# Gate broadcast of a normalise-convolve-gate kernel: each matmul contracts over 64 rows, in another order

### Which function is being tuned?

```python
def cosine_attention(x):                       # f: (B, C, N)
    colsum = f.sum(axis=2)
    score = einsum('bcn,bc->bn', f, colsum)
    return score / max(norm(score, axis=1), 1e-12)
# x: (16, 64, 256, 256) f32
v  = group_norm(x, G=32)
s  = cosine_attention(v)
y  = einsum('bchw,oc->bohw', v, pw_w) + pw_b
s_ = cosine_attention(y)
raise_sp  = softmax(s_ - s, axis=0)            # over the 16 images
att_score = sigmoid(s_ * (1 + raise_sp))[:, None]
out = x + y * att_score
```

### Which lines change?

The four gate matmuls of a pair are issued for quarters 0, 2, 1, 3 instead of 0, 1, 2, 3, and each contracts over 64 partitions instead of 128: quarters 0 and 1 over partitions 0 to 63, quarters 2 and 3 over 64 to 127. The rows left out hold zeros in the selection matrix for that quarter. The columns, the output regions, the waits and the semaphores stay as they were.

```diff
                         at_least(pe, gated, i * (SLOTS * PAIRS) + n - 1)
-                        for j in range(QUADS):
-                            last = nc.tensor.matmul(gate_ps[n % 2][:, j * PART:(j + 1) * PART], select[:, j, p, :],
-                                                    gate_rows[:, u % 2, :], start=True, stop=True)
+                        for j in (0, 2, 1, 3):
+                            rows = slice(j // 2 * 2 * QUAD, (j // 2 + 1) * 2 * QUAD)
+                            last = nc.tensor.matmul(gate_ps[n % 2][:, j * PART:(j + 1) * PART], select[rows, j, p, :],
+                                                    gate_rows[rows, u % 2, :], start=True, stop=True)
                         last.then_inc(gate_spread, 1)
```

### What did one profiled run look like?

How to read it: one execution, slowest core, us unless ns; L and a number is a source line. 1 busy time by engine, 2 the same in 40 slices (tenths; PEclk the granted TensorE clock), 3 DMA queues, 4 the chain that set the end, 5 groups by cost and what they waited for, 6 DMA issues and landing times.

```text
span 2136.2 us, 58158 instructions
## 1 busy us (share of the span) xinstructions
PE 1919.1 (90%) x23628; PEld 1161.6 (54%) x23628; DVE 1893.8 (89%) x1920; ACT 875.8 (41%) x1467; POOL 620.1 (29%) x733
## 2 busy tenths in 40 slices
PE   5777777777778889999999999999999999999997
PEld 5676766766777534444444444444444444444443
DVE  6787877878788599999999999999999999999998
ACT  0110100101101255555555555555555555555554
POOL 6666756667566111111111111111111111111100
PEclk9999999999999899999999999999999999999999
DMA  9999999999999399999999999999999999999985
GB/s 373 398 393 392 399 376 387 383 389 396 376 388 362 133 333 375 337 387 380 391 384 382 389 382 392 378 386 383 380 386 394 384 381 386 384 380 389 383 341 216
DMA packets 209145, 791.99 MB, mean 371 GB/s; under 512 B 16256, under 2 KB 16256, under 8 KB 208896
## 3 DMA queue, kind: packets, MB, share of 16 engines
q0 software_dynamic: 134400, 503.36, 63.5%
q1 hardware_dynamic: 74624, 286.77, 33.1%
HBM read 521.63 MB, written 268.44 MB: 370 GB/s over the span
## 4 chain that ended last, share of the span: by engine, by line
PE 48%; DVE 20%; DMA 15%; issue 10%; POOL 5%; ACT 2%; DVEq 1%; ACTq 0%; POOLq 0%
PE banks L561 26%; PE banks L574 10%; DMA tiles_in<-in_x,run_of_row 10%; DVE turned_or_y L962 7%; PE banks L593 7%; DVE turned_or_y L748 6%; DVE piece_x L968 5%; DMA turned_or_y<-in_x,run_of_row 4%; PE banks L408 4%; POOL tiles_in L346 4%; ACT turned_or_y L702 2%; POOL turned_or_y L346 1%; DVE turned_or_y L946 1%; PE banks L472 1%; DVE turned_or_y L939 1%
## 5 line engine op out<-in xcount | busy, mean ns | idle before, releaser
L561 PE MATMUL banks<-piece_x,conv_w 128*128 128x512 f32 x2024 | 967.2, 600 | 0.9 <-ACT turned_or_y L702 0.9
L702 ACT ACTIVATE turned_or_y<-banks,conv_b 128x512 f32<-128x512 f32 x1024 | 704.0, 688 | 501.7 <-PE banks L561 488.7
L408 PE MATMUL banks<-turned_or_y 128*64 128x65 f32 x15360 | 522.0, 228 | 172.5 <-DVE turned_or_y L748 130.3
L962 DVE TENSOR_TENSOR turned_or_y<-turned_or_y,banks 128x1024 f32<-128x1024 f32 x512 | 614.5, 1211 | 55.0 <-ACT turned_or_y L702 54.8
L968 DVE TENSOR_TENSOR piece_x<-turned_or_y,piece_x 128x1024 f32<-128x1024 f32 x506 | 610.4, 1217 | 0.0
L408 PEld LDWEIGHTS banks<-turned_or_y 128*64 128x64 f32 x15360 | 489.3, 142 | 209.6 <-DVE turned_or_y L748 142.6
L748 DVE STREAM_TRANSPOSE turned_or_y<-tiles_in 128x2048 f32<-128x2048 f32 x180 | 415.2, 2309 | 127.5 <-DMA tiles_in<-in_x,run_of_row 74.2
L364 POOL DMA_DIRECT2D piece_x<-in_x x237 | 166.4, 702 | 1180.2 <-DMA out<-piece_x 1143.3
L561 PEld LDWEIGHTS banks<-piece_x,conv_w 128*128 128x128 f32 x2024 | 343.6, 190 | 299.4 <-issue 176.0
L346 POOL DMA_INDIRECT tiles_in<-in_x,run_of_row x360 | 337.4, 937 | 198.0 <-DVE turned_or_y L748 133.1
L593 PEld LDWEIGHTS banks<-turned_or_y,grams_or_select 128*128 128x128 f16 x2048 | 194.5, 98 | 346.4 <-issue 247.9
(11 more groups left out here) (106 smaller groups left out, 283.2 us busy)
## 6 DMA issues: line engine op xcount, KB each, us to landing
out<-piece_x SPq DMA_DIRECT2D x253, 1024.0 KB, 9.1
piece_x<-in_x POOLq DMA_DIRECT2D x237, 1024.0 KB, 9.7
piece_x<-in_x SPq DMA_DIRECT2D x8, 2048.0 KB, 14.9
tiles_in<-in_x,run_of_row POOLq DMA_INDIRECT x360
tiles_in<-in_x POOLq DMA_DIRECT2D x3, 1024.0 KB, 8.5
out<-tiles_in SPq DMA_DIRECT2D x3, 1024.0 KB, 8.3
turned_or_y<-in_x,run_of_row POOLq DMA_INDIRECT x120
grams_or_select<-in_select SPq DMA_DIRECT2D x1, 1024.0 KB, 9.4
```

Source lines behind the costliest of these rows:

```text
L408: done = nc.tensor.matmul(gram_ps[h][d * C:(d + 1) * C, :], block[:, 0:C], block, start=first and j == 0, stop=last and j == BLOCKS // 2 - ...
L561: nc.tensor.matmul(y_ps[k], conv_w[:, p, :], x_of(i, u, p)[:, k * BANK:(k + 1) * BANK], start=True, stop=True).then_inc(conv_done, 1)
L702: nc.scalar.activation(y_sb[:, n % Y_SLOTS, k * BANK:(k + 1) * BANK], y_ps[k], ACT.Identity, bias=conv_b[:, p:p + 1], scale=1.0).then_inc( ...
L962: tt(y_sb[:, n % Y_SLOTS, :], y_sb[:, n % Y_SLOTS, :], gate_ps[n % 2], ALU.mult).then_inc(gated, 1)
```

### How fast was the old version?

| what | value |
|---|---|
| time, median of three runs (lowest to highest) | 2139.61 us (2137.49 to 2141.33) |
| the profiled execution's own time | 2137.92 us |
| its span in the trace | 2136.2 us |
| TensorE matmuls busy | 1919.1 us, 90% of the span |
| VectorE busy | 1893.8 us, 89% |
| ScalarE busy | 875.8 us, 41% |
| DMA, mean over the span | 371 GB/s |
| chain that ended last | PE 48%, DVE 20%, DMA 15%, issue 10%, POOL 5%, ACT 2% |

### What did the forecast say?

TensorE and VectorE were taken to bound each second-pass piece in turn; two gate groups saving 0.22 us each give 0.44 us a piece, 27 us over some 62 pieces, cut to 24 for partial overlap: 2115 us, range 2085 to 2158.

### Did it help?

Run time stayed within half a per cent, down by 0.44%.

| | before | changed |
|---|---|---|
| time, median of five runs (lowest to highest) | 2139.34 us (2137.49 to 2141.33) | 2129.63 us (2125.69 to 2136.68) |
| ratio to before, 95% interval | | 0.9956 (0.9935 to 0.9978) |
| the profiled execution's own time, and its span | 2137.92, 2136.2 us | 2125.69, 2124.0 us |
| chain that ended last, share of PE, of DVE | 48%, 20% | 66%, 10% |

The kernel became 0.44% faster, 9.7 us by the medians. The execution that was profiled is the fastest of the five. The granted TensorE clock was 1.00 from 1000 to 1800 us in both traces, the upper of its two levels.

The account below looks back on a forecast made before the run.

Parts of the forecast that it names:

- The two halves of the array overlap: Second-pass gate matmuls: upper and lower rows work side by side, as the scores' separate columns do (1449 us occupy 229.3).
- The limit that the forecast feared: Gate group: four weight loads of 98 ns in a row would take 0.39 us, leaving almost nothing to gain.
- A group falls from 0.44 to 0.22 us: Second pass: with overlapping row halves, a gate group of four matmuls drops from 0.44 to about 0.22 us.
- Everything else stays as it was: Second pass: the sum counted only 0.44 us a piece saved in two gate groups, with no added time elsewhere.
- strongest way to a slower time: Whole/half-array changes stop early weight loads: without overlap, 0.19 us more in six pairs a piece, 2190 us; slower 0.21.
- VectorE sets the pace in the other six pairs: Second pass, outside the scores stretch: VectorE hardly pauses, so the saving in the other six gate groups is lost.
- Only two groups a piece are worth anything, 27 us at full overlap: Two gate groups on the chain save about 0.22 us each, 0.44 us a piece, 27 us over some 62 pieces.

### Why was the prediction wrong in size?

The direction and the range held (2115 us forecast, 2085 to 2158; 2129.63 measured), but the gain was 9.7 us where 24 were forecast. The second pass works through 64 pieces, each of eight pairs of images. For each pair TensorE makes a convolution and then a gate group of four matmuls, and behind the first two groups of a piece the scores of the next piece.

- **The two halves of the array overlap: right.** The forecast took it from the scores, which use separate columns, that separate rows would work side by side too. With all four gate matmuls of a pair put into one half (two quarters then get a gate of zero), their group took 0.54 us and the kernel 2231.7 us; spread over both halves the group takes 0.33 us and the kernel 2129.6. The 0.21 us between them are the two matmul times that the overlap hides. The limit that the forecast feared, four weight loads of 0.10 us in a row, did not appear: the four took 0.11 us together.
- **A group falls from 0.44 to 0.22 us: wrong; this is the step that failed.** It fell to 0.33. The streaming did shrink to 0.22 us, but the sum put the change from the whole-array convolution to the half-array matmuls at nothing, and it costs 0.11 us: the gate's weights are no longer loaded behind the convolution, but only after a pause of 0.09 us at its end. So the stretch of a piece with the two scores, where the forecast sought its 0.44 us, gave 0.24 (8.44 to 8.20 us).
- **Everything else stays as it was: wrong for the same reason.** The convolution behind a gate group went from 1.72 to 1.91 us: the change back has the same pause of 0.09 us, and the other 0.10 are its weights, no longer loaded behind the gate matmuls. The forecast had this effect as its strongest way to a slower time, and priced it for the case that there is no overlap; it did not reckon with overlap and late loads at once.
- **VectorE sets the pace in the other six pairs: right before, no longer after.** With just two whole-array gate matmuls a pair (half of the gate is left out) these six took the same 13.36 us as before. In the changed kernel a pair costs TensorE 1.91 + 0.33 = 2.24 us, the six 13.44 us, and the chain stays on TensorE from pair to pair: 0.08 us lost where the forecast had nothing.
- **The balance.** Each piece has eight gate groups, and six of them are followed directly by a convolution. TensorE saves 8 x 0.11 = 0.88 us and loses 6 x 0.19 = 1.14 us a piece: its own work went up, by 0.26 us. The kernel is faster all the same, because before the change TensorE also lost 0.42 us a piece: its work came to 8 x 0.44 + 2 x 1.86 + 2 x 1.91 + 6 x 1.72 = 21.38 us (gates, scores, convolutions behind scores and behind gates), and at the first gate group it stood until VectorE had released the gate buffer. Now no such wait is left (busy 400 of 400 us, against 395.3). A piece went from 21.80 to 21.64 us, and 62 x 0.16 = 10 us. The forecast did not weigh added work against this wait, so that the time fell at all owes something to luck.
- **Only two groups a piece are worth anything, 27 us at full overlap: right, had the loads stayed covered.** With the two whole-array gate matmuls a pair, the stream is equally short and there are no half-array matmuls to change to: the piece took 21.36 us, the predicted 0.44 less, all of it in the stretch with the two scores, and the kernel 2115.0 us.

The main cause of the small gain is therefore the price of each change between whole-array and half-array matmuls, 0.11 us into the gate and 0.19 us out of it, because the next weights are not loaded ahead. That is 8 x 0.11 + 6 x 0.19 = 2.02 us of TensorE's time a piece. In the length of a piece it shows as 21.64 - 21.36 = 0.28 us against the kernel with a gate equally short and no such change, since there VectorE sets the pace; 62 x 0.28 = 17 us, and the medians lie 14.6 us apart. That the price sits at the change was tested by itself: with the last two gate matmuls of a pair on the whole array again, the convolution took 1.72 us once more, the price of the change back moved inside the group (0.54 us), and the kernel took 2164.2 us.

The alternating order that the change puts in has no part in it. With the order alone the kernel took 2138.3 us, as before; with the 64 rows alone, quarters in the old order, 2131.1 us, as with both.

The Trainium skill, page "TensorEngine Tiling (Array Packing)", section "Key Properties", says that changing the tiling mode drains TensorE and that tiles work independently of each other. The traces agree with both: each change here begins with a pause of 0.09 us, as a drain would leave it, and the two halves together need 0.33 us for what one half does in 0.54. The rest of the price, 0.02 us into the gate and 0.10 us out of it, is the weight load itself.

### What carries over to other kernels?

Matmuls on separate row halves did run side by side, but each change between whole and half array cost a pause and left the weight load behind it uncovered; so count the changes, not only the matmuls, and expect little when a few short half-array matmuls stand between whole-array ones. Putting the half-array work together behind one change should help, though no run here tried it. Price a change by two rows of the profile: the same whole-array matmul behind an equal neighbour, and behind one that uses another part of the array. When a group on the chain gets cheaper, add up the engine's work over the whole period again, for the groups next to it can get dearer.

### What did the runs show of the hardware?

The order of half-array matmuls did not matter. Issued as 0, 1, 2, 3, so that the first two share the upper half, a group took 0.33 us, exactly as alternated, and its four loads lay within 0.12 us. In both orders the four matmuls start in twos, within 0.01 us of each other, and the second two 0.12 to 0.13 us after the first. In one half alone four such matmuls need 0.54 us, 0.21 us more. The records don't say which quarter is which, so how the third gets past the second is open.

A change between whole and half array cost the same pause of 0.09 us in both directions. What came on top depended on the load behind it: 0.02 us for the f16 weights of the gate, 0.10 us for the f32 weights of the convolution. A convolution behind the scores, which use 32 columns at a time, took the same 1.91 us in both kernels.

The Trainium skill, page "TensorE: Matmul & The Clock Gate", section "The mechanism", says that matmuls start strictly in program order. If that held here, the two that start together with the quarters in the order 0, 1, 2, 3 would be quarters 0 and 1, which share a half; but with all four in one half none started together. So the traces speak against it, though no row names a quarter.
